# A slot table cut into pieces, respaced row scatters and four shared units on each side of the expert slots

## The edit

- `slot_table` is cut: its first comparison (`take_totals`) stays in unit 1, `slot_starts` comes in unit 2, `slot_experts` and `slot_rows` in unit 3; the shares move from units 2 to 6 to units 4 to 8.
- In the steps from 32 on, tiles 14, 15 and 16 are scattered in steps 32, 33 and 35 (before: 14 to 19, one in each step), and the first pick's scatter goes ahead of that step's `xT_lo`. Unit 0 scatters tiles 17 to 23 (before: 20 to 23), unit 1 tiles 24 to 31 as before.
- The scatters of tiles 24 to 31 count on a semaphore of their own; POOL no longer waits, ahead of tile 24, for all earlier ones to land.
- AHEAD falls from 5 to 4: four shared units run before the slots and four after them. XT falls from 3 to 2.
- At the end, loads of the two sums alternate, ScalarE scales four chunks before it takes the last unit's result, and VectorE alternates between lower and higher sums, with the last unit's result added ahead of the last chunks.

```diff
-    XT = 3
+    XT = 2
-    AHEAD = 5
+    AHEAD = 4
+    LOWER_FIRST = 3
+    SCALED_FIRST = 4
-    MOST = 16 * 2 * LATE_FROM
-    ALL = 16 * 2 * NT
+    MOST = 16 * (2 * LATE_FROM - 1)
+    SENT_ONE = 16
+    LATE = SENT_ONE + 16 * 2 * (NT - LATE_FROM)
...
-            return {NT: [14], NT + 1: [15], NT + 2: [16], NT + 3: [17], NT + 4: [18], NT + 5: [19]}.get(t, [])
+            return {NT: [14], NT + 1: [15], NT + 3: [16]}.get(t, [])
...
-                    sp.wait_ge(scattered, ALL)
+                    sp.wait_ge(scattered_late, LATE)
...
-            for s in range(XBUF):
+            for s in range(XBUF + 2):
                 load_rows(s)
...
-            load_sums(got1, 0, got_lower)
+            for c in range(LOWER_FIRST):
+                load_sums(got1, c)
...
-            load_sums(got2, T, got_higher)
+            for c in range(NC):
+                if c >= AHEAD:
+                    sp.wait_ge(g_ready, FIRST_PIECE[unit_of_chunk(c) + 1])
+                load_sums(got2, c)
+                if c + LOWER_FIRST < NC:
+                    load_sums(got1, c + LOWER_FIRST)
...
-                if i == LATE_FROM:
-                    pool.wait_ge(scattered, MOST)
-                for k in range(2):
+                if i == GROUPS[1][0]:
+                    pool.wait_ge(scattered_late, SENT_ONE)
+                for k in picks:
...
+                drain = isinstance(t, int) and t >= NT
+                if drain:
+                    for i in scatter_tiles(t):
+                        scatter(i, (0,))
...
                 for i in scatter_tiles(t):
-                    scatter(i)
+                    scatter(i, (1,) if drain else (0, 1))
...
-                    for i in range(20, 24):
+                    for i in range(17, 24):
...
+                if n == UNITS - 1:
+                    scale_sums(range(SCALED_FIRST))
                 take_sums(n)
...
-                    slot_table()
-                if TAIL_UNIT + 2 <= n < TAIL_UNIT + 7:
-                    shares(n - TAIL_UNIT - 2)
+                    take_totals()
+                if n == TAIL_UNIT + 2:
+                    slot_starts()
+                if n == TAIL_UNIT + 3:
+                    slot_experts()
+                    slot_rows()
+                if TAIL_UNIT + 4 <= n < TAIL_UNIT + 9:
+                    shares(n - TAIL_UNIT - 4)
...
             def combine():
-                dve.wait_ge(y_taken, UNITS)
-                for c in range(NC):
-                    dve.wait_ge(scaled, c + 1)
-                    o = slice(c * CH, (c + 1) * CH)
-                    dve.tensor_tensor(x_sb[:, o, :], x_sb[:, o, :], got1[:, o, :], ALU.add).then_inc(lower_added, 1)
-                dve.wait_ge(shares_ready, 1)
-                for c in range(NC):
-                    ...
+                add_lower(0)
+                for c in range(NC - 1):
+                    if c == NC - 2:
+                        add_sums(UNITS - 1)
+                    add_lower(c + 1)
+                    add_higher(c)
+                add_higher(NC - 1)
...
-                    pe.wait_ge(slots_ready, 1)
+                    pe.wait_ge(totals_taken, 1)
```

More of the change, by code:

```diff
@@ L304, in gated_attention_and_experts @@
         scattered = sem("scattered")
+        scattered_late = sem("scattered_late")
+        totals_taken = sem("totals_taken")
         first_totals = sem("first_totals")
@@ L544, in load_rows @@
                 if d is None:
-                    landed = sp.value_load(need[0:1, e:e + 1], min_val=MOST, max_val=ALL)
-                    sp.wait_ge(scattered, landed)
+                    landed = sp.value_load(need[0:1, e:e + 1], min_val=SENT_ONE, max_val=LATE)
+                    sp.wait_ge(scattered_late, landed)
                 else:
-                    sp.wait_ge(scattered, ALL)
+                    sp.wait_ge(scattered_late, LATE)
                 if s >= XBUF:
@@ L574, in _ @@
                 load_weights(d)
-            for s in range(XBUF, XBUF + 2):
-                load_rows(s)
             for d in range(OWN, WBUF):
@@ L583, in _, with load_sums @@
                     load_weights(found_of(s) + WBUF)
-            def load_sums(to, at, landed):
-                for c in range(NC):
[L587 to L591, removed]
+            def load_sums(to, c):
+                at, landed = (0, got_lower) if to is got1 else (T, got_higher)
+                sp.dma_start(to[:, c * CH:(c + 1) * CH, :].rearrange("p t d -> p (t d)"),
+                             ys[at + c * CT:at + (c + 1) * CT, :].rearrange("(p r) d -> p (r d)", p=P)).then_inc(
+                                 landed[c], 16)
             sp.wait_ge(rows_lo, SLOTS)
@@ L673, in tables, with scatter @@
                     pool.memset(expert_step[:, 2 * E:STARTS], 0.0).then_inc(tables_ready, 1)
-            def scatter(i):
+            def scatter(i, picks=(0, 1)):
                 pool.wait_ge(pos_ready, 1 + [i < z for _, z in GROUPS].index(True))
@@ L679, in scatter @@
                     pool.wait_ge(rows_zero, 16 * (XALL // (P * ZROWS)))
-                if i == LATE_FROM:
-                    pool.wait_ge(scattered, MOST)
-                for k in range(2):
+                if i == GROUPS[1][0]:
+                    pool.wait_ge(scattered_late, SENT_ONE)
+                for k in picks:
                     pool.indirect_dma_start(out=xs, out_offset=bass.IndirectOffsetOnAxis(pos[:, k, i:i + 1], 0),
-                                            in_=c_sb[:, i, :], in_offset=None).then_inc(scattered, 16)
+                                            in_=c_sb[:, i, :], in_offset=None).then_inc(
+                                                scattered_late if i >= LATE_FROM or i == k == 0 else scattered, 16)
             def scale_first(k, part):
@@ L739, in step @@
                 i = t - 4
-                if within(i) and not scatter_tiles(t):
+                if within(i) and not drain and not scatter_tiles(t):
                     pool.wait_ge(xn2_ready, i + 1)
@@ L909, in unit, with scale_sums @@
                     high(one)
+                if n == UNITS - 1:
+                    scale_sums(range(SCALED_FIRST))
                 take_sums(n)
-            def scale_sums():
-                for c in range(NC):
+            def scale_sums(chunks):
+                for c in chunks:
                     act.wait_ge(got_lower[c], 16)
@@ L923, in _ @@
             expert_units(unit)
-            scale_sums()
+            scale_sums(range(SCALED_FIRST, NC))
         @block.vector
@@ L1024, in shares, with take_totals, over, slot_starts @@
                     dve.tensor_tensor(top2[:, :], share_tmp[:, 2, :], share_tmp[:, 3, :], ALU.add).then_inc(shares_ready, 1)
-            def slot_table():
-                def over(v, shape, axis):
-                    return v.unsqueeze(axis).broadcast_to(shape)
+            def take_totals():
                 dve.wait_ge(totals_ready, 1)
                 everyone = [P, 2, E, JMAX]
-                then(dve.tensor_tensor(cmp_j[:, :, :, :],
-                                       p_totals.unsqueeze(1).unsqueeze(3).broadcast_to(everyone), more_than[:, :, :, :],
-                                       ALU.is_gt))
+                dve.tensor_tensor(cmp_j[:, :, :, :], p_totals.unsqueeze(1).unsqueeze(3).broadcast_to(everyone),
+                                  more_than[:, :, :, :], ALU.is_gt).then_inc(totals_taken, 1)
+            def over(v, shape, axis):
+                return v.unsqueeze(axis).broadcast_to(shape)
+            def slot_starts():
+                dve.wait_ge(totals_taken, 1)
                 then(dve.tensor_reduce(blocks_of[:, :, :], cmp_j[:, :, :, :], AX_X, ALU.add))
@@ L1052, in slot_table, with slot_experts @@
                                               in1=before_it[:, 0, :], op0=ALU.min, op1=ALU.add))
+            def slot_experts():
                 shape = [P, DYN, STARTS]
@@ L1057, in slot_table, with slot_rows @@
                 then(dve.tensor_reduce(slot_e[:, :], weighed[:, :, :], AX_X, ALU.add))
+            def slot_rows():
+                shape = [P, DYN, STARTS]
                 then(dve.tensor_tensor(weighed[:, :, :], started[:, :, :], over(key_step[:, :], shape, 1), ALU.mult))
@@ L1069, in needs @@
                 then(dve.tensor_tensor(few[:, :], p_totals, more_than[:, 1, :, 0], ALU.is_lt))
-                dve.tensor_scalar(need[:, :], few[:, :], float(ALL - MOST), float(MOST), ALU.mult,
+                dve.tensor_scalar(need[:, :], few[:, :], float(LATE - SENT_ONE), float(SENT_ONE), ALU.mult,
                                   ALU.add).then_inc(need_ready, 1)
@@ L1241, in unit, with add_lower, add_higher @@
                 hidden(raised_in(n), sums)
-            def combine():
-                dve.wait_ge(y_taken, UNITS)
-                for c in range(NC):
-                    dve.wait_ge(scaled, c + 1)
-                    o = slice(c * CH, (c + 1) * CH)
```

(20 more changed lines are left out.)

## The program it belongs to

```python
x = x + jnp.tanh(g_xattn[0]) * _L0_xattn_ref(ctx_1024, _layernorm(x), ...)   # 16 heads of 8
xf = _layernorm(x).reshape(-1, 128)                     # 4096 tokens
gates = jax.nn.sigmoid(xf @ Wg)                         # 8 experts
vals, idx = jax.lax.top_k(gates, 2)
vals = vals / vals.sum(axis=-1, keepdims=True)
shared = jax.nn.silu(xf @ Ws1) * (xf @ Ws3) @ Ws2       # 128 -> 256 -> 128
h = jax.nn.silu(einsum('td,edf->tef', xf, We1)) * einsum('td,edf->tef', xf, We3)
routed = einsum('tef,efd,te->td', h, We2, w)
x = x + jnp.tanh(g_ffn[0]) * ((shared + routed) / 3).reshape(x.shape)
```

## Baseline

| what | value |
|---|---|
| time, median of 3 runs | 403.06 us (399.54 to 404.37) |
| the profiled execution's own time, and its span | 403.95 us, 402.2 us |
| busy: PE, DVE, POOL, ACT | 333.4, 323.7, 264.7, 249.6 us |
| row scatters, POOL (L683) | 64 of 1014 ns, 64.9 us |
| share of the chain of waits: PE, POOL, DVE, "issue", ACT | 50, 12, 12, 12, 10% |

### Its profile

The page is one execution under the profiler, slowest core; times in us unless marked ns, Lnnn a source line. Parts: engine busy times, 40 slices in busy tenths (PEclk is TensorE's granted clock), DMA queues, the critical chain, the costliest instruction groups (busy, mean ns, idle before and its releaser), DMA issues.

```text
span 402.2 us, 10850 instructions
## 1 busy us (share of the span) xinstructions
PE 333.4 (83%) x3758; PEld 260.1 (65%) x3758; DVE 323.7 (80%) x864; ACT 249.6 (62%) x592; POOL 264.7 (66%) x372
## 2 busy tenths in 40 slices
PE   0599999999979999899985687998999999888800
PEld 0266667666747777677765465897888888777600
DVE  3378999889998999999998297898677777765667
ACT  1256788888865877567755433666666666555680
POOL 3384686768745798688775876776477777777200
PEclk9999999999997999699998596999999999999965
DMA  3969299991100000001010113855677766741747
GB/s 85 296 200 402 76 383 389 398 358 45 42 2 2 17 28 28 17 23 35 23 33 19 45 52 86 310 168 159 191 248 264 243 237 235 273 172 51 255 183 209
DMA packets 40468, 63.13 MB, mean 157 GB/s; under 512 B 5888, under 2 KB 25216, under 8 KB 40416
## 3 DMA queue, kind: packets, MB, share of 16 engines
q1 hardware_dynamic: 34288, 52.81, 38.0%
q0 software_dynamic: 4544, 9.38, 7.1%
q10 hardware_dynamic: 1584, 0.27, 0.4%
HBM read 17.39 MB, written 30.11 MB: 118 GB/s over the span
## 4 chain that ended last, share of the span: by engine, by line
PE 50%; POOL 12%; DVE 12%; issue 12%; ACT 10%; DMA 3%; DVEq 0%; SPq 0%; ACTq 0%; POOLq 0%
POOL expert_rows L683 9%; PE ps L1350 6%; PE ps L1409 5%; PE ps L1411 5%; PE ps L1410 5%; PE ps L1301 4%; PE ps L1339 3%; PE ps L1369 2%; ACT c_sb L919 2%; PE ps L1360 2%; PE ps L1437 2%; PE ps L1436 2%; PE ps L1435 2%; DVE row_max L1117 2%; PE ps L1460 2%
## 5 line engine op out<-in xcount | busy, mean ns | idle before, releaser
L683 POOL DMA_INDIRECT expert_rows<-c_sb,pos x64 | 64.9, 1014 | 18.8 <-issue 16.6
L1183 DVE TENSOR_TENSOR prob<-ps,probT 128x512 f32<-128x512 f32 x55 | 37.5, 690 | 26.8 <-ACT probT L874 13.2
L874 ACT ACTIVATE probT<-ps 128x512 f32<-128x512 f32 x55 | 32.6, 599 | 32.6 <-PE ps L1411 25.4
L725 POOL TENSOR_TENSOR k_mask<-k_st,head_mask 128x512 f32<-128x512 f32 x32 | 33.6, 1049 | 27.8 <-ACT k_st L838 27.6
L1117 DVE TENSOR_REDUCE row_max<-ps 128x16 f32<-128x1024 f32 x32 | 39.1, 1222 | 13.4 <-PE ps L1301 13.1
L1301 PE MATMUL ps<-k_mask,qT 32*64 32x256 f32 x512 | 44.7, 420 | 5.3 <-DVE prob L1123 4.5
L763 POOL DMA_INDIRECT token_sums<-probT,y_at x38 | 38.0, 1000 | 16.4 <-issue 10.4
L763 POOL DMA_INDIRECT token_sums<-prob,y_at x40 | 40.1, 1002 | 13.3 <-issue 11.3
L881 ACT ACTIVATE h_hi<-prob 128x512 fp32r<-128x512 f32 x55 | 34.4, 629 | 21.4 <-DVE prob L1183 21.4
L846 ACT ACTIVATE probT<-ps 128x512 f32<-128x512 f32 x64 | 35.1, 595 | 9.1 <-PE ps L1350 9.0
L1123 DVE TENSOR_TENSOR prob<-ps,row_max 128x1024 f32<-128x1024 f32 x32 | 39.2, 1224 | 1.1
(11 more groups left out here) (207 smaller groups left out, 971.5 us busy)
## 6 DMA issues: line engine op xcount, KB each, us to landing
expert_rows<-zeros SPq DMA_DIRECT2D x35, 520.0 KB, 5.6
wbuf_hi<-w_hi SPq DMA_DIRECT2D x15, 384.0 KB, 2.7
wbuf_lo<-w_lo SPq DMA_DIRECT2D x15, 384.0 KB, 3.3
c_sb<-expert_rows SPq DMA_DIRECT2D x12, 260.0 KB, 2.9
w_raw<-in_L_ffn_We_dram SPq DMA_DIRECT2D x24, 128.0 KB, 4.6
c_sb<-token_sums SPq DMA_DIRECT2D x8, 256.0 KB, 4.3
xT_lo<-token_sums SPq DMA_DIRECT2D x8, 256.0 KB, 5.1
out_dram<-x_sb SPq DMA_DIRECT2D x8, 256.0 KB, 2.4
```

The lines of the kernel that those rows point to most:

```text
L683: pool.indirect_dma_start(out=xs, out_offset=bass.IndirectOffsetOnAxis(pos[:, k, i:i + 1], 0), in_=c_sb[:, i, :], in_offset=None).then_inc ...
L1183: dve.tensor_tensor(h[:, q % 2, :], ps[:, up_bank(q, 1), :], act_g[:, q % 2, :], ALU.mult).then_inc(h_done, 1)
```

## Timing with the edit

Change in run time: +2.4%.

The changed kernel takes 412.23 us, median of 4 runs (409.52 to 413.71), beside 402.13 us for the kernel before: a ratio of 1.0235, 95% interval 1.0196 to 1.0273. It is slower by some 10 us. The profiled execution of it took 412.55 us, with a span of 410.2 us. The one of the kernel before, 403.95 us, lies 1.8 us above its median, so differences between stages of two profiles are good to some 2 us.

A forecast was written before the change was run, and what follows sets the result against it. The prediction took GpSimd's stream of row scatters, not TensorE, to bound the kernel where the change acts first. Terms -1.5 + 4.7 - 4.5 = -1.3 us, rounded to a 2 us gain, gave 401 us, range 394.5 to 406.

The forecast's parts named there:

- The first table slot begins about 1.5 us sooner: GpSimd's scatter stream before the table slots: 3.1 us of waiting removed, half given back, so the slot starts 1.5 us sooner.
- The wait ahead of the rows is free: TensorE before the slots: time saved there only brings it earlier to rows not yet there, priced at zero.
- The cut of the table frees TensorE's 4.15 us: Behind the slot table: TensorE's idle 4.15 us goes, but only brings it earlier to rows not yet there.
- One shared unit more behind the slots, 4.7 us: After the slots: one shared unit, moved from the time before them, adds 4.7 us at the end.
- The new order of the end, 4.5 us: Final sums: VectorE's own work, about 15 us, sets the end, near 394.9 in place of 399.45 us, 4.5 us sooner.
- The strongest other side: First table slots run at slower pace after TensorE idles, scatters end no sooner: about 406 us; slower by over 2%: 0.05.

## Looking back

### Why the prediction was wrong

The forecast was 401 us with a range of 394.5 to 406 us; the changed kernel takes 412.2 us, 2.35% more than the kernel before.

**Main cause.** The change takes one of five shared units out of the time before the slots, and that time did not get shorter. The rows of the first slots can be loaded only when the first 24 tiles have been scattered, and their load starts between 246.3 and 247.7 us in all five kernels that were profiled. With a unit less to do, TensorE waits 12.36 us there, and the unit is paid for behind the slots. Moving it alone, in the kernel before, costs 7.8 us (409.94 against 402.12 us). The other loss is the slot table. Its second half was put behind VectorE's wait for those same rows, and was ready at 263.5 us and not at 243.3 us. Put ahead of that wait, with nothing else changed, the kernel took 406.1 us, 6.1 us less (some 1.3 us of that, in the two profiles, is a clock that came back sooner and not the table). The new order of the end gives back nearly 5 us. With the unit back in front (which also brings the table ahead of the wait) the changed kernel took 401.63 us, 0.9985 of the kernel before (0.9963 to 1.0007): that undoes the whole loss.

Taken one after the other, by the medians: the moved unit alone adds 7.8 us (forecast: 4.7); the new end, the new scatters and the cut table, with its second half still ahead of the wait, take off 3.8 us (forecast: 6.0); that half behind the wait adds 6.1 us (forecast: nothing). Together that is the 10.1 us.

Point by point:

- *"The first table slot begins about 1.5 us sooner."* This is the step that failed: it began 7.0 us later (279.25 against 272.25 us). The forecast let it follow the last of the scatters, since the chain of waits of the kernel before goes through them to the load of that slot's rows. The scatters did end 2.4 us sooner (the last starts at 264.64 against 267.05 us), though not all of that is their new spacing: with the unit moved alone and the old scatters the last starts at 265.41 us. But that link of the chain was a near tie. In the kernel before, TensorE's last matmul ahead of that turn starts at 271.90 us for 0.28 us, and the rows had landed at 272.21 us (269.52 + 2.69), so it was idle for less than 0.1 us:

```profile
271.90 0.28 PE L1437 MATMUL ps<-h_lo,w_hi 128*128 128x256 f32 x1
272.25 0.66 PE L1449 MATMUL ps<-ident,c_sb 128*128 128x128 f32 x4
```

TensorE's own work from the first slot on was as long a path: it was busy for 20.97 of those 21.04 us. That work starts with slot 0's rows, which the forecast did not price: 1.5 us sooner than before, and then 29.5 us in place of 21.0 us.

- *The wait ahead of the rows is free.* The forecast said that what is saved ahead of the rows would "only bring TensorE earlier to rows that aren't there yet", and priced that at zero. The wait was right and the price wrong. TensorE comes out of it at half clock, and the shared piece behind it (the up projection of the last unit in front) takes 5.60 us in place of 3.06 us. And each engine takes its program in order: VectorE stood 8.77 us in front of slot 0's rows and then 4.93 us in front of slot 1's, with half of the table behind these waits, and SyncE had slot 6's rows queued behind weights that needed the table. The table's next instruction starts at 259.95 us, after all that the program has ahead of it, though its inputs were ready at 240.98 us. The Trainium skill, "TensorE: Matmul & The Clock Gate", section "Architectural detail: the array is 16× 32×32, not 1× 128×128", calls VectorE's queue strictly first in, first out. The trace agrees.
- *The cut of the table frees TensorE's 4.15 us.* These did go, but they were spent ahead of rows that came no sooner, and the cut exposed the second half of the table to a wait that the whole one had been clear of. The forecast says nothing of where that half goes, and so puts its cost at nothing, without asking what VectorE waits for in unit 2.
- *One shared unit more behind the slots, 4.7 us.* The term, given without its working, is right: from the turn of the last slot to the end, the kernel before takes 46.25 us and with the unit moved alone 51.09 us, 4.8 us more. But the move alone costs 7.8 us by the medians; of the 3.1 us beyond the forecast the profile shows 1.7 us between the first table slot and the last slot, and the rest is not placed.
- *The new order of the end, 4.5 us.* Right: with five units in front that last part takes 41.44 us under the new order and 46.25 us under the old, 4.8 us less; with four, 46.14 against 51.09 us, 5.0 us less. VectorE's work came to 15.2 us, forecast at 15.
- *The strongest other side* was named as the lower clock behind the wait, with 406 us. That part is there, some 2.5 us of it behind the first wait, but that wait is for slot 0's rows and not for the table's first ones, and the scatters did end sooner; the late table was not seen.

The spans add up: -1.5 us (slot 0's turn), +8.5 (slot 0 to slot 7), +1.1 (slot 7 to the last slot), -0.1 (the unit and the new order of the end together) make the 8.0 us between 402.2 and 410.2 us.

What stays open: the two row buffers in place of three came with the moved unit in every run, so their price is not separated. From slot 7, the first of the table, to the last slot, the kernels with two take 84.3 to 85.4 us and those with three 83.7 and 83.9 us, within what one profile can tell. With five units in front the changed kernel is no faster than the kernel before, though its end is 4.8 us shorter; the profiles show 1.4 us of what is lost ahead of that (the first table slot at 273.61 against 272.25 us), and the respaced scatters and the cut table were not run each by itself. Nor was it tried to put TensorE's turn of slot 0 behind the last shared unit in front, so that this unit's work could fill the wait.

### What to carry to other kernels

Before work is moved out of a stage, ask what sets the time of the stage's end. If it is a transfer with a fixed time, the work was free there and is paid for where it goes. When a piece of a program is cut and spread over later units, look for the wait that each engine will meet ahead of each piece, since all that stands behind it inherits it. And ask of the last link in a chain of waits how idle the waiting engine really was: here it was under 0.1 us, a second path was as long, and shortening the first gave nothing.

### What the hardware showed that was not expected

The clock can fall after the engine is at work again. In the changed kernel TensorE waits 1.44 us up to 264.1 us and then works on at full clock; at 265.9 us, amid matmuls, these begin to take 0.42 us in place of 0.28 us, and the granted clock is 0.50 from 266 to 268 us. So a pause of 1.4 us was followed by a second stretch at 1.2 GHz, and the next slot took 4.46 us in place of 2.80 us. Not every pause is: the wait of 2.00 us up to 276.61 us in the same profile was not, with a granted clock of 1.00 from 276 to 278 us.

In these five profiles, what the low clock costs behind a wait does not follow the wait's length. The shared piece behind slot 0's rows took 3.06 us in the kernel before, at full clock. Behind a wait of 6.71 us (five units in front) it took 5.61 us, behind 9.34 us (the unit moved alone) 4.70 us, behind 12.36 us (the changed kernel) 5.60 us and behind 12.95 us (the table early) 4.48 us.

The two levels are those that the Trainium skill, "TensorE: Matmul & The Clock Gate", gives in "What's actually happening". In "Wait — 56ns, not 53.3ns?" the Trainium skill states 426.7 ns between matmuls of 512 columns at the lower one and 215.7 ns at the higher. The trace agrees at the lower, with 0.43 us, and shows a little more at the higher, 0.23 us.
